# The value product of the first layer: high and low halves of V side by side in one stationary tile, and two stores moved in the opening

### Which function is being tuned?

```python
q = (x @ Wq + bq).reshape(b, t, 16, 32)          # layer 0
k = (inp @ Wk + bk).reshape(b, s, 16, 32)
v = (inp @ Wv + bv).reshape(b, s, 16, 32)
attn = softmax(einsum('bthd,bshd->bhts', q, k) / sqrt(32))
out = einsum('bhts,bshd->bthd', attn, v).reshape(b, t, 512)
x = x + out @ Wo + bo
x = x + (gelu(x @ W1 + b1) @ W2 + b2)
...
Q, K, V = relu(x @ Wq.T + bq), relu(ctx @ Wk.T + bk), relu(ctx @ Wv.T + bv)   # layer 1
scores = where(mask, Q_ @ K_.T / sqrt(32), NEG)
out = merge_heads(softmax(scores) * query_mask @ V_) + x
return layer_norm(out, gamma, beta)
```

### Which lines change?

In the first phase the stationary tile `v_cols` holds the high values of a head pair in 64 of its columns and the low values in the other 64 (for `e` = 1 the other way round). A chunk now takes four matmuls, the high and the low probabilities for each `e`, and `e` selects the bank of `acc`, so that a chunk fills both banks. In each bank 64 rows hold the product with the high values and 64 rows the product with the low values. ScalarE copies the low rows of each bank to `o_part` (`low_parts`), VectorE adds them to the high rows into `o_full`, ScalarE rounds `o_full` to `xo_hi`, and GpSimd, no longer VectorE, subtracts to get `xo_lo` (`low_values`). The next chunk waits for VectorE's sums of the chunk before. The second phase keeps six matmuls and `v_hl`; GpSimd clears its 8 KB per partition again after tile 15, and the first value load of layer 1 moves behind that. In the loop chunk 1 moves behind the second turn, and chunk 3 behind the first MLP output block. In the opening the stores of key blocks 8 and 9 move ahead of the loads of x, the two loads of x change places, and the order of the engines' work follows (the lists of GpSimd, ScalarE and VectorE in the opening are left out below).

```diff
     v_hl = at("v_hl", [P, 2, C, 2, P], F32R, base + 88 * KB)
+    v_cols = at("v_cols", [P, C, 2, P], F32R, base + 88 * KB)
+    o_full = at("o_full", [P, 2, N], F32, base + 92 * KB)
+    o_part = at("o_part", [P, 2, N], F32, base + 52 * KB)
     g_hi = at("g_hi", [P, 4, N], F32R, base + 96 * KB)
...
 
+        def halves(e):
+            return slice(64 * e, 64 * e + 64), slice(64 - 64 * e, 128 - 64 * e)
+
         def kv_low_done(eng, g):
...
                         for part in range(2):
-                            sp.dma_start(v_hl[g * S:(g + 1) * S, part, :, e,
-                                              (2 * e + g) * HD:(2 * e + g + 1) * HD].bitcast(F32),
-                                         src[e, g][:, part]).then_inc(v_loaded, 16)
+                            if layer:
+                                col = (2 * e + g) * HD
+                                dst = v_hl[g * S:(g + 1) * S, part, :, e, col:col + HD]
+                            else:
+                                col = (2 * (part ^ e) + g) * HD
+                                dst = v_cols[g * S:(g + 1) * S, :, e, col:col + HD]
+                            sp.dma_start(dst.bitcast(F32), src[e, g][:, part]).then_inc(v_loaded, 16)
 
...
                 load_w1(0)
+                for g in range(8, 10):
+                    store_kv(g)
                 sp.wait_ge(x_lo_made, 4)
+                sp.dma_start(x_res[:, 0], x0_dram[:, :, columns(0)]).then_inc(res_loaded[0], 16)
                 sp.dma_start(x_in[:], x0_dram[:, :, columns(1)]).then_inc(x_loaded, 16)
-                sp.dma_start(x_res[:, 0], x0_dram[:, :, columns(0)]).then_inc(res_loaded[0], 16)
                 sp.dma_start(tri[:], io["tri"]).then_inc(tri_loaded, 16)
...
                 sp.dma_start(scratch["neg"], neg_all[:]).then_inc(neg_stored, 16)
-                for g in range(8, 10):
-                    store_kv(g)
                 w2v = io["w2"].rearrange("(j p) n -> p j n", p=P)
...
                         following = next_keys(second, a)
-                        if following is not None:
+                        if following is not None and not (a.fixed and a.n == NT - 1):
                             sp.wait_ge(v_ready, 4 * a.n + 4)
...
                             sp.dma_start(wq1_raw[:], io["wq1"].rearrange("(c p) n -> p c n", p=P)).then_inc(late_loaded, 16)
+                            sp.wait_ge(v_rezeroed, 1)
+                            load_v(*following)
                     if a is None:
...
             pool.memset(k_hl[:].bitcast(F32), 0.0)
-            pool.memset(v_hl[:].bitcast(F32), 0.0).then_inc(kv_zeroed, 1)
+            pool.memset(v_cols[:].bitcast(F32), 0.0).then_inc(kv_zeroed, 1)
 
...
                                    ALU.mult).then_inc(probs_ready, 1)
+
+            def low_values(a, c):
+                pool.wait_ge(o_hi_made, 4 * a.n + c + 1)
+                pool.tensor_tensor(xo_lo[:, c], o_full[:, c % 2], xo_hi[:, c], ALU.subtract).then_inc(o_lo_made, 1)
 
...
                         for c in range(C):
+                            low_values(a, c)
+                        for c in range(C):
                             low_hidden_in(a, c)
-                        if not (a.fixed and a.n == NT - 1):
+                        if a.fixed and a.n == NT - 1:
+                            pool.memset(v_hl[:].bitcast(F32), 0.0).then_inc(v_rezeroed, 1)
+                        else:
                             split_x(a.n + 1)
...
 
+            def low_parts(a, c):
+                if a is None:
+                    return
+                n = 4 * a.n + c
+                act.wait_ge(v_ready, n + 1)
+                wait(act, v_added, 2 * n - 2)
+                for e in range(2):
+                    rows, other = halves(e)
+                    act.activation(o_part[rows, c % 2], acc[other, e], ACT.Copy).then_inc(o_part_made, 1)
+
             def values(a, c):
...
                     return
-                act.wait_ge(v_ready, 4 * a.n + c + 1)
-                act.activation(xo_hi[:, c], acc[:, c % 2], ACT.Copy).then_inc(o_hi_made, 1)
+                act.wait_ge(v_added, 8 * a.n + 2 * c + 2)
+                act.activation(xo_hi[:, c], o_full[:, c % 2], ACT.Copy).then_inc(o_hi_made, 1)
 
...
                 if not second:
+                    low_parts(a, 0)
+                gelu(second, m, 5)
+                high_probs(a, 2)
+                if not second:
                     values(a, 0)
-                gelu(second, m, 5)
+                gelu(second, m, 6)
                 if not second:
-                    values(a, 1)
-                high_probs(a, 2)
-                gelu(second, m, 6)
+                    low_parts(a, 1)
                 high_probs(a, 3)
...
                 if not second:
+                    low_parts(a, 2)
                     if a is None:
...
                         split_high(wq1[0], wq1_raw, 1, wq1_hi_made)
+                    values(a, 1)
                     values(a, 2)
+                    low_parts(a, 3)
                     values(a, 3)
...
                     return
+                n = 4 * a.n + c
+                x = x_res[:, a.u, c]
                 if second:
...
                         dve.wait_ge(sum_step, 3 * (a.n - NT) + 3)
-                    dve.wait_ge(v_ready, 4 * a.n + c + 1)
-                    x = x_res[:, a.u, c]
+                    dve.wait_ge(v_ready, n + 1)
                     dve.tensor_tensor(x, acc[:, c % 2], x, ALU.add).then_inc(v_done, 1)
                 else:
-                    dve.wait_ge(o_hi_made, 4 * a.n + c + 1)
-                    dve.tensor_tensor(xo_lo[:, c], acc[:, c % 2], xo_hi[:, c], ALU.subtract).then_inc(v_done, 1)
+                    wait(dve, o_lo_made, n - 1)
+                    for e in range(2):
+                        rows, other = halves(e)
+                        dve.wait_ge(o_part_made, 2 * n + e + 1)
+                        dve.tensor_tensor(o_full[rows, c % 2], acc[rows, e], o_part[rows, c % 2], ALU.add).then_inc(v_added, 1)
 
...
                 low_hidden(m, 5)
-                values(second, a, 1)
+                if second:
+                    values(second, a, 1)
                 low_probs(a, 2)
                 low_hidden(m, 6)
+                if not second:
+                    values(second, a, 1)
                 low_probs(a, 3)
...
                     values(second, a, 2)
+                    add_mlp(second, m, 4)
                     values(second, a, 3)
-                    add_mlp(second, m, 4)
-                    add_attention(a, 0)
-                    add_attention(a, 1)
                     add_mlp(second, m, 5)
-                    add_attention(a, 2)
-                    add_attention(a, 3)
+                    for c in range(C):
+                        add_attention(a, c)
                     add_mlp(second, m, 6)
...
                     pe.wait_ge(v_loaded, 128 * a.half + 128)
-                if c < 2:
-                    pe.wait_ge(q_read, n + 3)
+                if second:
+                    if c < 2:
+                        pe.wait_ge(q_read, n + 3)
+                    else:
+                        pe.wait_ge(v_done, n - 4 * NT - 1)
+                    i = 0
+                    for e in range(2):
+                        for part, x in ((0, pT_hi), (0, pT_lo), (1, pT_hi)):
+                            mm = pe.matmul(acc[:, c % 2], v_hl[:, part, c, e], x[:, c % 2, e], start=(i == 0), stop=(i == 5))
+                            i += 1
                 else:
-                    pe.wait_ge(v_done, n - 1)
-                i = 0
-                for e in range(2):
-                    for part, x in ((0, pT_hi), (0, pT_lo), (1, pT_hi)):
-                        mm = pe.matmul(acc[:, c % 2], v_hl[:, part, c, e], x[:, c % 2, e], start=(i == 0), stop=(i == 5))
-                        i += 1
+                    if c == 0:
+                        pe.wait_ge(q_read, n + 4)
+                    else:
+                        pe.wait_ge(v_added, 2 * n)
+                    for e in range(2):
+                        pe.matmul(acc[:, e], v_cols[:, c, e], pT_hi[:, c % 2, e], start=True, stop=False)
+                        mm = pe.matmul(acc[:, e], v_cols[:, c, e], pT_lo[:, c % 2, e], start=False, stop=True)
                 mm.then_inc(v_ready, 1)
...
                 if c == 0:
-                    pe.wait_ge(v_done, n + 4)
+                    pe.wait_ge(v_added, 2 * n + 8)
                 if c >= 2:
...
                 for k in range(C):
+                    if c == 0:
+                        pe.wait_ge(o_lo_made, n + k + 1)
                     for w, x in ((hi, xo_hi), (hi, xo_lo), (lo, xo_hi)):
...
                 if b == 0:
-                    pe.wait_ge(v_done, 4 * a.n + 4)
+                    pe.wait_ge(v_done, 4 * (a.n - NT) + 4)
                 if b >= 2:
...
                 first(second, m, 5)
-                values(second, a, 1)
+                if second:
```

(53 more changed lines are left out.)

### What did one profiled run look like?

How to read it: one execution, slowest core, us unless ns; L and a number is a source line. 1 busy time by engine, 2 the same in 40 slices (tenths; PEclk the granted TensorE clock), 3 DMA queues, 4 the chain that set the end, 5 groups by cost and what they waited for, 6 DMA issues and landing times.

```text
span 2576.3 us, 33924 instructions
## 1 busy us (share of the span) xinstructions
PE 2509.3 (97%) x12360; PEld 2101.5 (82%) x12360; DVE 1352.5 (52%) x1936; ACT 1135.2 (44%) x1638; POOL 869.4 (34%) x605
## 2 busy tenths in 40 slices
PE   8899999999999999999999999999999999999996
PEld 7688888888888888888888888888888888888885
DVE  6455544555445554455432555555565655556566
ACT  5434333343333433334333454555445544554554
POOL 5421222212222122221202255444444554444445
PEclk9899999999999999999999999999999999999998
DMA  6602222022220222202243112121211112121200
GB/s 221 211 24 82 86 87 82 10 82 87 86 78 14 82 87 86 69 23 82 70 136 123 33 39 69 50 74 65 74 65 55 35 56 67 65 74 65 73 18 33
DMA packets 150937, 187.84 MB, mean 73 GB/s; under 512 B 58033, under 2 KB 66481, under 8 KB 150833
## 3 DMA queue, kind: packets, MB, share of 16 engines
q1 hardware_dynamic: 150832, 186.30, 21.9%
HBM read 110.25 MB, written 75.76 MB: 72 GB/s over the span
## 4 chain that ended last, share of the span: by engine, by line
PE 85%; DVE 7%; ACT 3%; issue 2%; POOL 1%; SPq 1%; DMA 1%; DVEq 0%; ACTq 0%
PE mlp L1233 26%; PE mlp L1255 23%; PE acc L1282 12%; PE acc L1365 7%; PE acc L1349 6%; PE turned L1332 4%; DVE row_max L912 2%; PE scores L1314 2%; DVE probs L914 2%; PE scores L1316 2%; PE scores L1318 2%; PE acc L1378 1%; ACT g_full L650 1%; ACT g_hi L656 1%; DVE pT_lo L942 1%
## 5 line engine op out<-in xcount | busy, mean ns | idle before, releaser
L420 POOL TENSOR_TENSOR probs<-probs,row_inv 128x1024 f32<-128x1024 f32 x126 | 240.3, 1907 | 747.8 <-DVE row_inv L935 532.2
L875 DVE TENSOR_TENSOR g_lo<-g_full,g_hi 128x512 fp32r<-128x512 f32 x256 | 212.4, 830 | 520.2 <-ACT g_hi L656 520.2
L650 ACT ACTIVATE g_full<-mlp,bias 128x512 f32<-128x512 f32 x256 | 176.3, 689 | 361.1 <-PE mlp L1233 360.9
L599 ACT ACTIVATE probs<-probs 128x1024 f32<-128x1024 f32 x126 | 133.5, 1060 | 355.3 <-DVE probs L914 355.3
L889 DVE TENSOR_TENSOR x_res<-mlp,x_res 128x512 f32<-128x512 f32 x192 | 132.2, 688 | 253.4 <-PE mlp L1255 253.4
L425 POOL TENSOR_TENSOR h_lo<-x_res,h_hi 128x512 fp32r<-128x512 f32 x64 | 82.5, 1290 | 419.0 <-ACT h_hi L642 419.0
L1233 PE MATMUL mlp<-h_hi,w1b_hi 128*128 128x512 f32 x512 | 204.9, 400 | 5.5 <-DVE x_res L889 5.5
L1282 PE MATMUL acc<-xo_hi,wq_hi 128*128 128x512 f32 x512 | 202.0, 395 | 3.5 <-DVE k_lo L1079 2.4
L1255 PE MATMUL mlp<-g_hi,w2b_hi 128*128 128x512 f32 x512 | 203.9, 398 | 0.3
L1233 PE MATMUL mlp<-h_hi,w1a_hi 128*128 128x512 f32 x512 | 202.1, 395 | 0.0
L1282 PE MATMUL acc<-xo_lo,wq_hi 128*128 128x512 f32 x512 | 200.3, 391 | 0.0
(11 more groups left out here) (176 smaller groups left out, 5896.3 us busy)
## 6 DMA issues: line engine op xcount, KB each, us to landing
x_in<-in_xT SPq DMA_DIRECT2D x16, 1024.0 KB, 7.1
x_res<-in_xT SPq DMA_DIRECT2D x16, 1024.0 KB, 12.6
x_hi_scratch<-h_hi SPq DMA_DIRECT2D x16, 1024.0 KB, 9.9
x_lo_scratch<-h_lo SPq DMA_DIRECT2D x16, 1024.0 KB, 11.6
y_scratch<-x_res SPq DMA_DIRECT2D x16, 1024.0 KB, 4.7
h_hi<-x_hi_scratch SPq DMA_DIRECT2D x16, 1024.0 KB, 5.4
h_lo<-x_lo_scratch SPq DMA_DIRECT2D x16, 1024.0 KB, 7.7
x_res<-y_scratch SPq DMA_DIRECT2D x16, 1024.0 KB, 5.3
```

What stands on the lines that cost most here:

```text
L420: pool.tensor_tensor(p3, p3, row_inv[:, c % 2].unsqueeze(2).to_broadcast([P, HEADS, S]), ALU.mult).then_inc(probs_ready, 1)
L599: act.activation(probs_of(a, c), probs_of(a, c), ACT.Exp, scale=SCALE).then_inc(exp_made, 1)
L650: act.activation(g_full[:, j % 2], mlp[:, j % 2], ACT.Gelu_apprx_tanh, bias=b1[:, JH * second + j:JH * second + j + 1]).then_inc(gelu_made, 1)
L875: dve.tensor_tensor(g_lo[:, j % 4], g_full[:, j % 2], g_hi[:, j % 4], ALU.subtract).then_inc(g_lo_made, 1)
```

### What were the times without the change?

| | before |
|---|---|
| median of 3 runs | 2574.99 us (2574.05 to 2580.88) |
| profiled execution | 2578.15 us, its span 2576.3 us, granted clock 0.994 |
| PE (matmul) busy | 2509.3 us, 97% |
| VectorE (DVE) busy | 1352.5 us, 52% |
| ScalarE (ACT) busy | 1135.2 us, 44% |
| GpSimd (POOL) busy | 869.4 us, 34% |
| chain that ended last, by engine | PE 85%, DVE 7%, ACT 3%, issue 2%, POOL 1%, SPq 1%, DMA 1% |

### Did it help?

| | before | after |
|---|---|---|
| median of 4 runs | 2575.59 us (2574.05 to 2580.88) | 2555.61 us (2554.22 to 2556.97) |
| span of the profiled execution | 2576.3 us | 2555.2 us |

The account below looks back on a forecast made before the run. The prediction took TensorE to bound the first phase. From 2575 us it took 29 us for the matmuls removed and added 3 us for waits, with stores and clearing at nothing: 2549 us, between 2543 and 2560 us.

Parts of the forecast that it names:

- TensorE's list in the first phase: First phase: TensorE, busy 80.12 of 80.50 us, bounds the period; eight matmuls less give 1.81 us a tile, 29.0 us over sixteen.
- The price of a matmul: Chunks 2 and 3, first phase: twelve matmuls take 2.72 us, so one costs 0.227 us.
- The short wait ahead of chunk 3: Each first-phase tile: ScalarE and VectorE first finish the last GELU block; 0.1 to 0.3 us, giving back 2 to 4 us over sixteen tiles.
- about 5 us of new work a tile: First phase: added copies on ScalarE, sums on VectorE, subtraction on GpSimd; about 5 us per tile each, all with room.
- Ahead of chunk 2 there is no wait: First phase: copies and sums need 2.1 us with handovers; twelve MLP matmuls, 2.72 us, stand between, so chunk 2 should not wait.
- the term for both ends of the phase: Stores and the clearing between the phases: nothing on balance, 3 us either way.
- The strongest way to the other side: Copy, sum, round, subtract late before chunk 3 and projection, about 1 us each per tile: 32 us come back, time near 2578 us.

### Why was the prediction right in direction and range, and where its sum was off?

The forecast was 2549 us, between 2543 and 2560, and faster with a chance of 0.93; the kernel took 2555.61 us, against 2575.59.

**The main cause is TensorE's list in the first phase, eight matmuls shorter for each tile.** A steady period fell from 80.77 to 79.15 us; fourteen of them are 22.6 us, more than the whole gain of 20 us. With two throw-away matmuls put back into each chunk and all else as changed, the period was 80.74 us, that of the kernel before. The price of a matmul, 0.227 us, was read right from the step between neighbours, and not from its recorded length of 0.39 us, which overlaps with the next one.

**The short wait ahead of chunk 3 was foreseen.** The forecast took 0.1 to 0.3 us a tile for it, since the GELU's last block stands ahead of the sums on ScalarE and VectorE, and 3 us for all tiles. The trace shows this order and 0.21 us, 3.4 us for sixteen tiles, so a tile gives 1.6 and not 1.81 us. Ahead of chunk 2 there is no wait, as forecast. The forecast put about 5 us of new work a tile on each of three engines; VectorE gained 3.25 us only, as the subtraction left it. The three engines are busy for 54% of a period at most, and the added work cost nothing else.

**The step that failed is the term for both ends of the phase.** The sum took the gain for sixteen tiles and put the moved stores and the clearing between the phases at nothing on balance, and at 3 us either way. What the change brought at the two ends took some 6 us, and so tiles 0 and 15 gave nothing there. With the eight matmuls of each tile put back, the kernel took 6.1 us more than the kernel before (2583.12 beside 2577.06 us), at the same steady period. The two ends:

- Between the phases the time rose by 3.1 us, where tile 15's eight matmuls would have made it fall by 1.6. The eight value loads of layer 1, which SyncE had issued ahead of its wait for the projection, were put between the weight loads and the key mask's load. The mask came later, ScalarE waited 12.8 us for it instead of 8.3, and TensorE waited 2.7 us for ScalarE's GELU and then ran seven matmuls at 1.2 GHz and others partly so, 1.6 us more. With the value loads moved behind the mask's load the stage took 168.4 instead of 172.7 us, 1.2 us less than before the change, and TensorE did not wait. Two other kernels kept the value loads ahead of the mask's load: with the throw-away matmuls TensorE waited 2.5 us, and with the key stores put back in the opening 1.2 us, so the loss varies. In the three traces where the value loads did not stand there it did not wait.
- In the opening the time fell by 0.3 instead of 1.6 to 1.8 us. TensorE's one wait of 11.7 us became two, 11.3 us together, for the sums on VectorE, and matmuls at the lower clock (steps of 0.427 us) followed each of the two, where they had followed one. The longer one goes back to ScalarE, where the rounding of a key block waited 7.9 us for an earlier block's store and the next probabilities stood behind it. There the list does not set the time: with the throw-away matmuls the opening took only 0.5 us more, and with the stores put back 0.8 us more. What the early stores gave alone, in the kernel before, was 2.3 us of the opening in one trace and no difference in the time. With the stores put back, the changed kernel's opening is 0.5 us longer than the one before, though it has eight matmuls less. How the opening's loss divides between the stores, the new sums and the clock is left open.

Together that is the 6 us by which the forecast was too low, 4.7 us between the phases and some 1.5 us in the opening. It is twice what the forecast allowed for this term; the time fell into the forecast's range because the range was wider than its terms.

**The strongest way to the other side did not come.** For it the chain of copy, sum, round and subtract had to be late by about 1 us twice a tile. It is late by 0.21 us once, ahead of chunk 3, and the projection does not wait.

The trace shows both clock levels by the step between matmuls of 512 columns: 0.427 us where the granted clock is 0.50, 0.227 us where it is 1.00. The Trainium skill, in "TensorE: Matmul & The Clock Gate", section "Wait — 56ns, not 53.3ns?", gives 426.7 ns and about 215.7 ns for them; the trace agrees on the first and shows 5% more on the second. It was SyncE's list that put the mask late, by what stands ahead of it there: the mask's load was issued 7.0 us sooner once the eight value loads stood behind it. The Trainium skill says in "DMA: Bandwidth & Descriptors", the section on the anatomy of one DMA, that a wait for a semaphore happens on the issuing sequencer and that the DMA engines just consume their queues. No run here shows such a wait at this place: SyncE issued the first value load within 0.05 us of the load ahead of it, and what delayed the mask was the issue of the eight loads, 8.71 us.

### What carries over to other kernels?

Where TensorE's list is full, count matmuls at the step between neighbours, and check for each chunk what the engines behind it must finish before the next one. Here twelve matmuls, 2.72 us, stood between two chunks and hid all of it but 0.21 us. Do not carry a steady period's gain over to the first and the last tile: here loads, stores and SyncE's one list took some 6 us there, and the eight loads that were moved ahead of another load delayed its issue by 7.0 us. Compare stages between instructions that both kernels have, and look at the waits as well: a stage of 168.4 instead of 172.7 us told what the time of a run, which varies by as much, could not. But the same stage, in the same order, took 169.5 us in another trace, so one trace of a stage is not enough.

### What did the runs show of the hardware?

- A copy by ScalarE of 64 rows took as long as one of 128, 593 ns for 64 x 512 against 599 ns for 128 x 512, and a sum by VectorE of 64 rows as long as a subtraction of 128, 688 against 686 ns. The split by rows saved nothing.
- Not each wait of TensorE was followed by the lower clock. Behind steps that came 1.3 and 2.4 us late (with the stores put back, and with the stores ahead alone) the clock stayed at its upper level, and the steps at 0.227 us but for the first; behind steps 2.7 and 2.9 us late (with the throw-away matmuls, and after the change) seven matmuls took 0.43 us each, and the first of these came 0.6 and 1.4 us after the restart.
- The mask's first load, of 32 KB, landed in 7.8 to 12.1 us where it was issued behind 5 MB of weight loads and three stores of 1 MB; the median of the eight such loads of the kernel is 1.8 us.
